# Self-attention of a decoder layer: TensorE's program written out without loops, scores as three single-pass products, and tile 6 placed inside the weighing

**Profile.** One profiled execution on the slowest core, in us unless ns is written; L12 is line 12 of the kernel. 1 busy time (PEld: TensorE's weight loads), 2 busy tenths in 40 slices (PEclk: granted clock), 3 DMA queues, 4 the chain that ended last, 5 costly groups with the idle time before them and its releaser, 6 DMA issues. The chain is left out here.

```text
span 2069.9 us, 59303 instructions
## 1 busy us (share of the span) xinstructions
PE 1766.1 (85%) x24330; PEld 1281.1 (62%) x24331; DVE 1164.6 (56%) x2279; ACT 773.7 (37%) x1679; POOL 496.5 (24%) x652
## 2 busy tenths in 40 slices
PE   7988888889889888889888957999999815999997
PEld 5666666666566666666666645777677513667675
DVE  5665566566566566556566734766666531455553
ACT  4444444445444444444444521334334301122221
POOL 1111131111121111121111112443444243233332
PEclk8998999999899899889899988999999956999999
DMA  7423334233243242243242322111111074201110
GB/s 230 116 71 91 80 93 99 69 90 90 68 118 75 71 105 65 71 112 78 71 105 65 89 68 71 51 51 52 51 51 51 1 290 164 96 29 32 33 33 15
DMA packets 110287, 169.21 MB, mean 82 GB/s; under 512 B 15016, under 2 KB 75767, under 8 KB 109784
## 3 DMA queue, kind: packets, MB, share of 16 engines
q1 hardware_dynamic: 104472, 146.37, 26.0%
q0 software_dynamic: 5280, 13.80, 2.1%
q10 hardware_dynamic: 288, 5.24, 0.6%
HBM read 67.68 MB, written 31.49 MB: 48 GB/s over the span
## 5 line engine op out<-in xcount | busy, mean ns | idle before, releaser
L510 DVE TENSOR_REDUCE nmax<-S 128x1 f32<-128x640 f32 (+7 forms) x512 | 364.1, 753 | 329.4 <-PE S L335 322.3
L449 ACT ACTIVATE prob<-S,nmax 128x640 f32<-128x640 f32 (+7 forms) x512 | 375.7, 739 | 395.5 <-DVE nmax L510 395.5
L331 PE MATMUL S<-ks,qs 64*128 64x512 f32 (+3 forms) x1536 | 349.1, 567 | 47.0 <-ACT prob L449 46.0
L367 PE MATMUL O<-x2r,vrep 32*64 32x256 f32 (+4 forms) x8192 | 315.2, 296 | 55.1 <-issue 54.3
L367 PE MATMUL O<-turned,vrep 32*64 32x256 f32 (+4 forms) x8192 | 316.0, 296 | 8.4 <-issue 8.4
L367 PEld LDWEIGHTS O<-x2r,vrep 32*64 32x64 f32 x8192 | 269.2, 133 | 53.7 <-issue 35.5
L367 PEld LDWEIGHTS O<-turned,vrep 32*64 32x64 f32 x8192 | 268.9, 133 | 34.2 <-issue 34.2
L331 PEld LDWEIGHTS S<-ks,qs 64*128 64x128 f32 x1536 | 139.5, 203 | 174.9 <-issue 99.1
L525 DVE STREAM_TRANSPOSE x2r<-prob 128x512 f32<-128x512 f32 (+3 forms) x256 | 152.1, 594 | 151.6 <-PE O L367 151.6
L259 POOL TENSOR_TENSOR ob<-ob,xin 128x1024 f32<-128x1024 f32 x32 | 75.2, 2350 | 642.1 <-ACT ob L463 642.1
L313 PE MATMUL O<-ot,wh 128*128 128x512 f32 x512 | 180.9, 432 | 16.8 <-issue 16.8
(11 more groups left out here) (158 smaller groups left out, 2388.6 us busy)
## 6 DMA issues: line engine op xcount, KB each, us to landing
vrep<-v SPq DMA_DIRECT2D x512, 128.0 KB, 2.4
ot<-attention_t SPq DMA_DIRECT2D x8, 2048.0 KB, 8.1
w<-in_ffn_W SPq DMA_DIRECT2D x16, 1024.0 KB, 9.7
wraw<-in_attn_W_qkv SPq DMA_DIRECT2D x64, 192.0 KB, 3.1
attention_t<-ob SPq DMA_DIRECT2D x16, 512.0 KB, 2.7
attention_t<-ob SPq DMA_DIRECT2D x128, 64.0 KB, 1.7
sorted_rows<-zero SPq DMA_DIRECT2D x1, 5148.0 KB, 18.2
x2r<-sorted_rows POOLq DMA_DIRECT2D x39, 132.0 KB, 2.4
```

Source lines behind the costliest of these rows:

```text
L331: pe.matmul(S[h][:, at], qs[rows, t * P:(t + 1) * P], ks[rows, keys], start=True, stop=True)
L367: mm = pe.matmul(O[h * D:(h + 1) * D, a, cols], vrep[rows, par, q, k, h * D:(h + 1) * D], x[h][rows, at, k % 4, q, :], start=(k == 0 and q ...
L449: act.activation(prob[:, h, PROB_AT[t]:PROB_AT[t] + (t + 1) * P], S[h][:, base:base + (t + 1) * P], ACT.Exp, bias=nmax[:, t, h:h + 1], acc ...
L510: dve.tensor_reduce(nmax[:, t, h:h + 1], S[h][:, base:base + (t + 1) * P], AX.X, ALU.max, negate=True).then_inc(max_ready, 1)
```

**Starting point.**

| what | value |
|---|---|
| median of three timed runs (lowest to highest) | 2065.72 us (2055.31 to 2068.05) |
| the profiled execution's own time | 2071.54 us |
| its span in the profile | 2069.9 us |
| TensorE busy | 1766.1 us, 85% of the span |
| VectorE busy | 1164.6 us, 56% |
| ScalarE busy | 773.7 us, 37% |
| GpSimd busy | 496.5 us, 24% |
| mean granted TensorE clock | 0.916 of full speed |

**Reference program.**

```python
b, l, _ = inputs.shape                    # 4, 1024, 256
qkv = inputs @ W_qkv                      # 256 -> 3 * 16 * 64
q, k, v = jnp.split(qkv, 3, axis=-1)      # each as (b, l, H, D)
score = jnp.einsum('bihd,bjhd->bijh', q, k) / D ** 0.5
mask = jnp.tril(jnp.ones((l, l), dtype=score.dtype))[None, :, :, None]
masked_score = score * mask + 1e+30 * (mask - 1.0)
wmat = jax.nn.softmax(masked_score, axis=2)
out = jnp.einsum('bijh,bjhd->bihd', wmat, v).reshape(b, l, H * D)
return out @ W_out
...
x = _layernorm(x + attn(x)); x = _layernorm(x + xattn(x, ctx)); x = _layernorm(x + ffn(x))
```

**Modification.** TensorE's loops over the pairs and over the cross-attention groups become Python loops, so that its whole program is one straight line; the other engines keep their loops. The scores of a tile are three F32R products (low queries with high keys, high with low, high with high), each at least 256 keys wide. ScalarE writes the high parts as it copies the projections out of PSUM; the low parts are made by VectorE (K0 and Q1, directly from PSUM) and by GpSimd (Q0 and K1, from a further copy `whole` that ScalarE writes). The high and low keys of the first half are held twice, for even and for odd pairs. In a pair's iteration tile 6's scores stand between the weighing of tiles 5 and 6 and not behind the weighing; Q0 and K0 of the next pair come before tile 7's scores and V0 and V1 after them; `put` copies banks 0 and 1 first and banks 2 and 3 second.

```diff
-        qs = sb("qs", [P, L])
-        ks = sb("ks", [P, L])
+        qh = sb("qh", [P, L], F32R)
+        ql = sb("ql", [P, L], F32R)
+        kh = sb("kh", [P, 3, 512], F32R)
+        kl = sb("kl", [P, 3, 512], F32R)
...
# GpSimd
+            def low(k, u):
+                high_part, low_part = ((x[:, 2] for x in (kh, kl)) if u == K1 else
+                                       (x[:, (u // K1) * 512:(u // K1 + 1) * 512] for x in (qh, ql)))
+                pool.wait_ge(whole_ready, 2 * k + (Q0, K1).index(u) + 1)
+                pool.sem_inc(passed, 1)
+                pool.tensor_tensor(low_part, whole[:, :], high_part.bitcast(F32),
+                                   ALU.subtract).then_inc(lo_ready, 1)
...
                         reciprocals(n - 1, par)
+                    low(n, K1)
...
                         shares(n - 1)
-
+                    if not (last and n8 == PAIRS - 1):
+                        low(n + 1, Q0)
...
# TensorE
-            def scores(n, t):
+            def scores(n, par, t):
                 if t == 0:
-                    pe.wait_ge(qk_ready, 4 * n + 2)
+                    pe.wait_ge(lo_ready, 2 * n + 1)
+                    pe.wait_ge(low_ready, 2 * n + 1)
...
-                    n_cols = min(width - 512 * c, 512)
+                    n_cols = max(min(width - 512 * c, 512), 256)
                     at = slice(base + 512 * c, base + 512 * c + n_cols)
-                    keys = slice(512 * c, 512 * c + n_cols)
+                    keys = slice(0, n_cols)
+                    part = par if c == 0 else 2
+                    for i, (q, k) in enumerate(((ql, kh), (qh, kl), (qh, kh))):
+                        for h in range(2):
+                            rows = slice(h * D, h * D + D)
+                            pe.matmul(S[h][:, at], q[rows, t * P:(t + 1) * P], k[rows, part, keys],
+                                      start=(i == 0), stop=(i == 2))
-                    for h in range(2):
-                        rows = slice(h * D, h * D + D)
-                        pe.matmul(S[h][:, at], qs[rows, t * P:(t + 1) * P], ks[rows, keys], start=True, stop=True)
...
-                before(3, 4, 5, 6, 7)
-                scores(n, 6)
+                before(3, 4, 5)
+                scores(n, par, 6)
+                before(6, 7)
                 if not last:
                     if not first:
-                        pe.wait_ge(put_ready, 2 * n)
+                        pe.wait_ge(put_ready, 2 * n - 1)
...
                     pe.wait_ge(split, 2 * n + 1)
-                    project(n + 1, 1 - par, V0)
                     project(n + 1, 1 - par, Q0)
-                scores(n, 7)
-                if not last:
                     pe.wait_ge(split, 2 * n + 2)
                     project(n + 1, 1 - par, K0)
+                scores(n, par, 7)
+                if not last:
...
+                        pe.wait_ge(put_ready, 2 * n)
+                    project(n + 1, 1 - par, V0)
                     project(n + 1, 1 - par, V1)
-                    scores(n + 1, 0)
-                    scores(n + 1, 1)
-            pairs(pe, iteration)
+                    scores(n + 1, 1 - par, 0)
+                    scores(n + 1, 1 - par, 1)
+            for n in range(NI):
+                iteration(n, n % 2, n == 0, n == NI - 1)
...
# ScalarE
+            def high(k, par, u):
+                act.wait_ge(pr_ready, done(k, u))
+                high_part = (kh[:, par] if u == K0 else kh[:, 2] if u == K1
+                             else qh[:, 0:512] if u == Q0 else qh[:, 512:1024])
+                scale = 1.0 if u in (K0, K1) else D ** -0.5
+                act.activation(high_part, O[:, BANK[u]], ACT.Copy, scale=scale).then_inc(hi_ready, 1)
+                if u in (Q0, K1):
+                    wait(act, lo_ready, 2 * k if u == Q0 else 2 * k + 1)
+                    act.activation(whole[:, :], O[:, BANK[u]], ACT.Copy,
+                                   scale=scale).then_inc(whole_ready, 1)
...
                 expo(n, 6)
                 if not last:
-                    values(n + 1, V0)
-                    keep(n + 1, Q0)
-                expo(n, 7, (0,))
-                if not last:
-                    keep(n + 1, K0)
-                expo(n, 7, (1,))
+                    high(n + 1, 1 - par, Q0)
+                    high(n + 1, 1 - par, K0)
+                expo(n, 7)
+                if not last:
+                    values(n + 1, V0)
                     values(n + 1, V1)
...
# VectorE
+            def low(k, par, u):
+                dve.wait_ge(hi_ready, 4 * k + (2 if u == K0 else 4))
+                high_part, low_part = (kh[:, par], kl[:, par]) if u == K0 else (qh[:, 512:1024], ql[:, 512:1024])
+                dve.scalar_tensor_tensor(out=low_part, in0=O[:, BANK[u]], scalar=1.0 if u == K0 else D ** -0.5,
+                                         in1=high_part.bitcast(F32),
+                                         op0=ALU.mult, op1=ALU.subtract).then_inc(low_ready, 1)
...
                     row_max(n, t, 1)
+                    if t == 2:
+                        low(n, par, Q1)
...
-                for t in (4, 5, 6):
+                for t in (4, 5):
                     row_max(n, t, 0)
                     row_max(n, t, 1)
-                    turn(n, par, t - 1, 0)
-                    turn(n, par, t - 1, 1)
+                    if t == 4:
+                        turn(n, par, 3, 0)
+                        turn(n, par, 3, 1)
+                row_max(n, 6, 0)
+                row_max(n, 6, 1)
+                for t in (4, 5):
+                    turn(n, par, t, 0)
+                    turn(n, par, t, 1)
                 row_max(n, 7, 0)
                 row_max(n, 7, 1)
+                if not last:
+                    low(n + 1, 1 - par, K0)
...
# TensorE, cross-attention groups
-            group(0, 0, True, False)
-            group(1, 1, False, False)
-            with pe.Fori(1, NG // 2 - 1) as m_:
-                batch[0] = m_
-                group(2 * m_, 0, False, False)
-                group(2 * m_ + 1, 1, False, False)
-            batch[0] = B - 1
-            group(NG - 2, 0, False, False)
-            group(NG - 1, 1, False, True)
+            for g in range(NG):
+                batch[0] = g // 2
+                group(g, g % 2, g == 0, g == NG - 1)
```

More of the change, by code:

```diff
@@ L80, in self_attention @@
         ident = sb("ident", [P, P])
+        whole = sb("whole", [P, 512])
         identq = sb("identq", [P, 2, P], BF16)
@@ L86, in self_attention @@
         O = ctx.enter_context(nc.psum_tensor("O", [P, 4, 512], F32))
-        V0, Q0, K0, V1, K1, Q1 = range(6)
+        Q0, K0, V0, V1, K1, Q1 = range(6)
         BANK = {V0: 2, Q0: 1, K0: 0, V1: 3, K1: 0, Q1: 1}
-        zero = sb("zero", [P, ROW])
+        zero = rb[:, 0:ROW]
         g_loaded = sem("g_loaded")
@@ L102, in self_attention @@
         pr_ready = sem("pr_ready")
-        qk_ready = sem("qk_ready")
+        hi_ready = sem("hi_ready")
+        whole_ready = sem("whole_ready")
+        lo_ready = sem("lo_ready")
+        low_ready = sem("low_ready")
         v_ready = sem("v_ready")
@@ L118, in self_attention, with done @@
         block = ctx.enter_context(nc.Block())
+        def done(k, u):
+            return (V0, V1, Q0, K0).index(u) + 1 if isinstance(k, int) and k == 0 and u < K1 else 6 * k + u + 1
         wv = w_qkv.rearrange("(kt p) (three c) -> p kt three c", p=P, three=3)
@@ L278, in batch @@
                         shares(n - 1)
+                    if not (last and n8 == PAIRS - 1):
+                        low(n + 1, Q0)
+            low(0, Q0)
             batch(0, True, False)
@@ L315, in project @@
                 mm.then_inc(pr_ready, 1)
-            def scores(n, t):
+            def scores(n, par, t):
                 if t == 0:
-                    pe.wait_ge(qk_ready, 4 * n + 2)
+                    pe.wait_ge(lo_ready, 2 * n + 1)
+                    pe.wait_ge(low_ready, 2 * n + 1)
                 if t == 4:
-                    pe.wait_ge(qk_ready, 4 * n + 4)
+                    pe.wait_ge(lo_ready, 2 * n + 2)
+                    pe.wait_ge(low_ready, 2 * n + 2)
                 wait(pe, p_ready, 16 * n + (0 if t < 2 else 2 * t - 2 if t < 4 else 2 * t))
@@ L325, in scores @@
                 for c in range((width + 511) // 512):
-                    n_cols = min(width - 512 * c, 512)
+                    n_cols = max(min(width - 512 * c, 512), 256)
                     at = slice(base + 512 * c, base + 512 * c + n_cols)
-                    keys = slice(512 * c, 512 * c + n_cols)
+                    keys = slice(0, n_cols)
[5 more added lines that the diff above has]
+                                      start=(i == 0), stop=(i == 2))
+                for m in range(2):
                     for h in range(2):
                         rows = slice(h * D, h * D + D)
-                        pe.matmul(S[h][:, at], qs[rows, t * P:(t + 1) * P], ks[rows, keys], start=True, stop=True)
```

(77 more changed lines are left out.)

**Estimate beforehand.** TensorE was taken to bound the self-attention, so whatever leaves its instruction stream shortens the stage. The sum was 2066 - 120 - 10 + 25 - 20, about 1940 us, with 1900 to 1985 holding it 8 times in 10.

**After the run.** Run time went down by 5.7%.

The changed kernel takes 1943.42 us (median of four runs, 1930.68 to 1950.3) against 2060.51 us before: the ratio is 0.943, with a 95% interval of 0.935 to 0.950. The prediction was 1940 us. The total was met; most of the terms that it was added up from were not.

The account below looks back on a forecast made before the run.

Parts of the forecast that it names:

- the jumps of TensorE's loop: Self-attention loop edges: standstill plus slow clock cost about 8.2 us each; one entry and 14 rounds, about 120 us saved.
- the cross-attention loop: Two to three edges in the cross-attention groups, at the same price with other engines closer behind, may give 10 us.
- the new scores: Self-attention scores: three F32R products at 0.93 us a chunk instead of 1.0, offset by narrow tiles; counted as zero.
- a new wait: Q0 right behind the weighing needs the first half of `put`: some 0.8 us a pair, 25 us in all.
- a wait saved: The new order saves part of TensorE's 5.5 us waits for exponentials in five pairs, about 20 us.
- one jump: Self-attention loop edge: 2.69 us standstill, then 9.89 us busy that would be 5.7 at 0.98; about 8.2 us.
- strongest way to the other side: Long-program fetching causes stalls; straight code adds three per pair, 173 us against 120 gained, about 2115 us; slower: 0.04.
- idle time: ScalarE's two extra copies, VectorE's two and GpSimd's two subtractions were claimed to fit into those engines' idle time.

**Why the prediction was right in the total and wrong in its parts.**

The prediction said: the jumps of TensorE's loop cost 120 us, the cross-attention loop 10, the new scores nothing, a new wait 25, a wait saved 20; together 1940 us. The kernel took 1943 us. The main cause of the gain is that TensorE's unexplained standstills, those with nothing to wait for but issue, went from 114.6 to 44.7 us in the self-attention, and that its clock with them rose from 0.91 to 0.97 of full speed. Two parts of the change did that: TensorE's loop over the pairs written out, and tile 6's scores placed ahead of the weighing's narrow products. The prediction counted on the first alone.

The self-attention from 70 us to ScalarE's last copy of a weighed sum (`put`), in us, by the profiles. The last four columns are TensorE's idle time by what ended it: nothing but issue, ScalarE's exponentials, `put`, and VectorE's low half of Q1.

| kernel | length | TensorE busy | clock | issue | exponentials | `put` | low half of Q1 |
|---|---|---|---|---|---|---|---|
| before | 1168.0 | 1010.3 | 0.91 | 114.6 | 36.9 | 0 | 0 |
| straight program alone | 1101.0 | 974.1 | 0.94 | 77.7 | 42.0 | 0 | 0 |
| and tile 6 inside the weighing | 1080.0 | 957.8 | 0.97 | 27.7 | 50.4 | 35.5 | 0 |
| and the whole new order, f32 scores | 1014.5 | 942.4 | 0.99 | 27.2 | 16.8 | 20.9 | 0 |
| and three-product scores (the change) | 1046.5 | 937.3 | 0.97 | 44.7 | 3.4 | 21.1 | 31.0 |

The rows close to within 9 us. In whole-kernel medians the steps are 2010, 1977, 1916 and 1943 us.

1. **The jump back, right in kind, oversized.** The prediction took one jump (8.2 us) and counted 15. There are 13, and in the mean a pair with a jump took 41.5 us where the loop's other pairs took 35.0. In the price of that one jump, 5.5 us are a stretch of 11.2 us less 5.7 us of work at full clock; its busy time of 9.89 us is only 4.2 us above that, and the rest is idle time. The straight program alone saved 62 us of the whole time and not 120. A loop of four pairs, with 6 jumps, saved 29 us and left long pairs only at the jumps, so the jump itself is the cost. The standstill there and the half clock behind it were read rightly.

2. **A term that was missing: standstills in the narrow products.** In the kernel before, TensorE also stood still in the weighing's end, where products are 128 to 32 columns wide: 38 times, 1.6 us in the mean, 61.7 us in all. The prediction named such stalls only as its strongest way to the other side and did not ask which part of the change touches them. Putting tile 6's scores in front of those narrow products, alone, took the stalls from 74.9 to 25.3 us and the straight kernel from 2010 to 1977 us, although a new wait of 35.5 us for ScalarE came with it. Putting them one weighed tile later, in the whole new order with f32 scores, brought about half of the stalls back (25.3 to 49.0 us) and cost 48 us.

   What precedes the end of such a stall is seen in the queue that carries instructions. In the stretch of the straight kernel (the kernel before with only the loop over the pairs written out) from 636 to 642 us nothing else is moved; its line of GB/s in 40 slices of 0.15 us, the queue's line, and the standstill in it:

```profile
GB/s 0 0 0 0 0 0 0 0 0 0 0 0 109 0 0 0 0 0 0 0 0 0 0 0 0 0 0 0 0 0 0 0 0 0 0 0 0 109 0 0
...
q8 instruction: 2, 0.03, 2.8%
...
640.63 0.27 PE L367 MATMUL O<-turned,vrep 32*64 32x64 f32 x1 [2.20 <-issue]
```

   A block of instructions passes at 637.8 us, TensorE goes on at 640.63. In this kernel's self-attention all 43 standstills over 0.8 us end 2.1 to 3.0 us behind such a packet, though the packets are 6.9 us apart in the mean; so do all 60 in the kernel before, those behind the jump among them, and all 23 in the changed kernel. (With the loop put back into the changed kernel it is 33 of 68; the others end later.) The straight kernel's stage has 159 of these packets of 16 KB for 40522 products and weight loads, about 255 to a packet, and no two follow each other in less than 3.3 us. TensorE consumes 235 products and 235 weight loads in the 3.4 us ahead of that standstill, and 33 and 34 in 5 us of scores and projections (647 to 652 us): in the narrow products it uses instructions up nearly twice as fast as packets were ever seen to bring them. That the supply of instructions is what runs out fits all of this and the effect of the place; the trace has no record of the fetch itself, so this stays a reading.

   The Trainium skill, "Runtime: NRT & Kernel Launch", section "Instruction fetch mechanics", says that a taken branch to a target outside the window that is loaded breaks the sequential prefetch and stalls execution; this case agrees (52.0 us in 26 stalls at 13 jumps). The same section says that the fetch is otherwise hidden because instructions are dispatched more slowly than they arrive; by this trace that does not hold for narrow products, where the straight program still stood still for 74.9 us.

3. **The clock goes with it.** Behind a standstill TensorE's granted clock falls to half speed, 1.2 of 2.4 GHz, though not each time. In the straight kernel's stage 22 of the 23 stretches at half clock begin within 2 us of the end of a standstill over 0.8 us with nothing to wait for but issue; the 23rd begins behind a wait for an exponential. Two stretches of the straight kernel (the clock is the third number from the end, before DMA share and GB/s):

```profile
605.60:610.00 4.40, 4.31 (x79) 2.59 (x80) 1.77 (x5) 1.09 (x2) 1.89 (x1) 0.61 0.01 4
640.60:645.00 4.40, 4.37 (x110) 3.40 (x111) 3.11 (x6) 1.38 (x3) 1.97 (x1) 1.00 0.02 4
```

   Both follow a standstill (1.69 and 2.20 us); after the first, tile 6's scores took 3.03 us where they take 1.77 at full speed. In steps of 2 us, the clock lies under 0.9 in 76 of 551 steps of the straight kernel and in 18 of 507 with the whole new order and f32 scores. This is why TensorE's busy time fell with its idle time. The Trainium skill, "TensorE: Matmul & The Clock Gate", section "What's actually happening", describes a throttled default that activity releases. The levels here, 0.50 from 606 to 609 us and 1.00 from 610 to 614 us in the straight kernel, are those that it names.

4. **The scores are not neutral, they cost about 30 us.** The prediction compared 0.93 with 1.0 us for a chunk of 512 keys and counted zero. The products are cheaper than that: TensorE is busy 8.6 to 8.9 us for most pairs' scores where it was busy 9.7 to 11.7, often 11.3. Only 1.1 us a pair of this are the products' own. TensorE's busy time for the scores of one pair, in the kernel before, in the change with f32 scores and in the change itself (the clock is again the third number from the end):

```profile
71.87:107.28 35.41, 11.30 (x50) 4.54 (x50) 0.93 0.35 88
...
74.10:106.10 32.00, 9.71 (x48) 4.11 (x48) 1.00 0.38 97
...
569.78:602.58 32.80, 8.60 (x72) 6.00 (x72) 1.00 0.40 97
```

   The same f32 products take 9.71 us at full clock; the rest of the 11.3 is half clock behind a standstill, which the new order takes away by itself. And the change with f32 scores in place of the three products takes 1916 us, not 1943 (1014.5 us of the stage, not 1046.5). The scores' busy time in the stage falls by 31 us with the three products (298.5 to 267.4), but TensorE's whole busy time by 5 only, at a clock of 0.97 for 0.99. Against this stand 31.0 us in which the weighing waits for VectorE's low half of Q1 (made behind three copies of ScalarE, one of them new; the prediction had put this work into "idle time" of those engines without looking at the chain) and 17.5 us more of issue, less 13.4 us of waits for exponentials. With the low halves left out the kernel took 1926 us. How the loss divides between low halves and products is not settled, since the intervals of that run's ratio and the changed kernel's overlap (0.928 to 0.937 and 0.935 to 0.950; with f32 scores it is 0.922 to 0.927).

5. **The waits of the new order were sized well, the new order was not.** The wait for `put` was forecast at 25 us and is 21.1; exponentials were forecast to give back 20, and the new order with f32 scores gave 20.1 (36.9 to 16.8), with the three products 33.5 (36.9 to 3.4). But the order as a whole, which the prediction put at 25 - 20 = 5 us of loss, gains 93 us with f32 scores: 33 by tile 6's place alone, and 61 more by the rest, where the waits for exponentials and for `put` fall by 33.6 and 14.6 us and TensorE is busy for 15.4 us less. Which part of that rest does it (Q0 and K0 ahead of tile 7, V0 and V1 behind it, the copies by banks, the other engines' orders) was not tried apart. Tile 6 and that rest depend on each other: with tile 6 put back behind the weighing and the rest kept, the time was 2053 us, 137 more, of which by the stage 53 us are the stalls, 63 us the wait for tile 6's exponential and 42 us busy time at the slower clock, less 21 us of wait for `put`.

6. **The cross-attention loop gave 0.8 us, not 10.** It has one jump back, and the kernel before has no standstill of issue in that stage's trace. Why that jump costs nothing was not tried.

So the total was right by luck, because errors cancelled: the jumps were given some 60 us too much, and the order over 90 us too little, of which the scores took some 30 back.

**What to carry to other kernels.**

Group an engine's idle time by "issue" apart from its loop edges: stalls that recur in straight code, here mostly in a run of very short instructions, are a term of their own, and a few long instructions placed ahead of that run took two thirds of them away (74.9 to 25.3 us). Price a loop's jump by the mean difference between pairs with and without it and by a count of jumps, not by one edge; even so 85 us were expected here and 62 measured. When a faster product needs its operands prepared by other engines, follow that chain up to the wait that it ends in; here a saving of 1.1 us a pair on the busiest engine ended as a loss. And compare two forms of a product at the same clock: 2.5 us a pair seemed saved as long as one of them was timed partly at half clock.

**What the runs showed of the hardware that I had not expected.**

The straight program does not end TensorE's issue stalls: 74.9 us are left in 49 pieces, all in the weighing, and in the new order a shift of one tile's scores by one weighed tile moves them from 25.3 to 49.0 us. A packet of instructions passed 2.1 to 3.0 us before TensorE went on, at all 43 standstills over 0.8 us of that program. And a standstill of about 2 us can halve the granted clock for some 3 to 10 us behind it, or leave it at 1.00.
